# Slots of the second layer taken two by two, other orders in the opening and in the last step, and the last rows in halves

## What was changed

For iterations 36 to 63 `short_step` is replaced by `pair_step`. It takes two slots at a time, with `scores_t` ahead of `scores`, `pv` between the two slots, and the turns and one projection behind the second. The bank table has new entries for it. The last iterations become `last_step` and `last_rows`: the last job's rows go through turning, normalising, projection and residual in two halves, and its shift goes from GpSimd to VectorE. In the opening, the scaling and turning of job 3, one split of a weight half, `net_mods(1)` and some steps of the third iteration stand in another order.

```diff
+PAIR_BANKS = {"mB": 0, "q0": 2, "o0": 0, "o1": 1, "q1": 2, "mA": 0, "oT": 1, "V": 2, "TA": 0, "out": 1}
...
 tensor:
+            def pair_step(i):
+                for p in range(SLOTS // 2):
+                    scores_t(i - 1, 2 * p)
+                    scores(i, 2 * p)
+                    if p == 0:
+                        pv(i - 2, 3)
+                    else:
+                        pv(i - 1, p - 1)
+                    scores_t(i - 1, 2 * p + 1)
+                    scores(i, 2 * p + 1)
+                    if p == 0:
+                        max_turn(i - 1, 1)
+                        if on(i + 1):
+                            project_qk(i + 1, 0)
+                    if p == 1:
+                        o_turn(i - 2)
+                        if on(i + 1):
+                            project_qk(i + 1, 1)
+                    if p == 2:
+                        max_turn(i, 0)
+                        turn_attn(i - 2)
+                        if on(i + 1):
+                            project_v(i + 1)
+                    if p == 3:
+                        if on(i + 2):
+                            turnA(i + 2)
+                        project_out(i - 2)
...
+            def last_step():
+                j = JOBS - 1
+                scores_t(j, 0)
+                scores_t(j, 1)
+                pv(j - 1, 3)
+                max_turn(j, 1)
+                scores_t(j, 2)
+                scores_t(j, 3)
+                o_turn(j - 1)
+                pv(j, 0)
+                scores_t(j, 4)
+                scores_t(j, 5)
+                turn_attn(j - 1)
+                pv(j, 1)
+                scores_t(j, 6)
+                scores_t(j, 7)
+                pv(j, 2)
+                project_out_half(j - 1, 0)
+                pv(j, 3)
+                project_out_half(j - 1, 1)
...
+            def last_rows():
+                j = JOBS - 1
+                o_turn(j)
+                for tt in range(TT):
+                    wait(pe, n.o_normed, j, 1, tt + 1)
+                    for t in range(KT):
+                        last = turn(s_bank[tt][:, t * P:(t + 1) * P], attn[:, tt, t * P:(t + 1) * P])
+                    last.then_inc(n.a_turned, 1)
+                for tt in range(TT):
+                    wait(pe, n.a_low, j, 1, tt + 1)
+                    project_out_half(j, tt)
...
 vector:
+            def pair_step(i):
+                add_res(i - 3)
+                maxima(i, 0)
+                if on(i + 1):
+                    norm_lowA(i + 1)
+                maxima(i, 1)
+                sumsB(i - 3)
+                moments(i - 3, 1, n.msB, False)
+                maxima(i, 2)
+                if on(i + 1):
+                    qk1_lower(i + 1, 0)
+                maxima(i, 3)
+                norm_o(i - 2)
+                maxima(i, 4)
+                if on(i + 1):
+                    qk1_lower(i + 1, 1)
+                maxima(i, 5)
+                attn_low(i - 2)
+                maxima(i, 6)
+                gainB(i - 3)
+                maxima(i, 7)
...
 scalar:
+            def pair_step(i):
+                exps(i - 1, 0)
+                take_o(i - 2, 3)
+                exps(i - 1, 1)
+                take_m(i - 1, 1)
+                if on(i - 4, 1):
+                    scale_row(i - 4)
+                exps(i - 1, 2)
+                if on(i + 1):
+                    qk1_higher(i + 1, 0)
+                take_o(i - 1, 0)
+                exps(i - 1, 3)
+                exps(i - 1, 4)
+                if on(i + 1):
+                    qk1_higher(i + 1, 1)
+                take_o(i - 1, 1)
+                exps(i - 1, 5)
+                take_m(i, 0)
+                attn_high(i - 2)
+                exps(i - 1, 6)
+                take_o(i - 1, 2)
+                if on(i + 1):
+                    take_v(i + 1)
+                exps(i - 1, 7)
+                if on(i + 2):
+                    affineA(i + 2)
+                    norm_highA(i + 2)
...
 opening, tensor:
                     if sl == 0:
                         max_turn(0, 1)
+                    if sl == 1:
                         turnA(3)
...
 opening, vector:
+            net_mods(1)
             maxima(0, 0)
-            net_mods(1)
...
-            scaleA(3)
             second_step()
...
                     if sl == 0:
-                        low_half(1, 0)
+                        scaleA(3)
...
                     if sl == 3:
                         qk_lower(2, 0)
+                        low_half(1, 0)
```

More of the change, by code:

```diff
@@ L228, in bank_number @@
         def bank_number(j, name):
+            if name == "out" and j == JOBS - 2:
+                return 2
             if name == "q1" and j < OPENED:
                 return 1
+            if name in PAIR_BANKS and SHORT < j + (-1 if name == "V" else MADE_AFTER[name]) < JOBS:
+                return PAIR_BANKS[name]
             if name == "V":
@@ L381, in o_turn @@
                 for tt in range(TT):
-                    o = take_bank(j, f"o{tt}", n.o_normed, j + 1)
+                    o = take_bank(j, f"o{tt}", n.o_normed, j + 1 + (tt if j == JOBS - 1 else 0))
                     for g in range(4):
@@ L444, in project_out, with project_out_half @@
                     pe.wait_ge(w1_low, 3)
-                o = take_bank(j, "out", n.res_added, j + 1)
                 for tt in range(TT):
[L447 to L451, removed]
+                    project_out_half(j, tt)
+            def project_out_half(j, tt):
+                if j == JOBS - 2:
+                    wait(pe, n.a_low, j, 1, 1)
+                if j == JOBS - 1:
+                    o = t_bank[tt]
+                elif tt == 0:
+                    o = take_bank(j, "out", n.res_added, j + 1)
+                else:
+                    o = bank(j, "out")
+                at = 0 if j == JOBS - 1 else tt * D
+                c = slice(tt * P, (tt + 1) * P)
+                last = exact(o[:, at:at + D], [((ath[:, k, c], atl[:, k, c]),
+                                                         (w(wh[0], k, 768, 1024), w(wl[0], k, 768, 1024)))
+                                                        for k in range(KT)])
+                if tt == TT - 1 or j == JOBS - 1:
+                    last.then_inc(n.out_made, 1)
             def ffn_in(j, o, p, w_h, w_l, made):
@@ L578, in third_step @@
                         max_turn(2, 0)
+                    if sl == 5:
                         project_out(0)
@@ L672, in _ @@
                 long_step(i)
-            for i in range(SHORT, LAST_ITERATION + 1):
-                short_step(i)
+            short_step(SHORT)
+            for i in range(SHORT + 1, JOBS):
+                pair_step(i)
+            last_step()
+            last_rows()
         @block.vector
@@ L853, in last_scale_row, with last_rows @@
                      .then_inc(n.scaled_row, 1)
+            def last_rows():
+                j = JOBS - 1
+                first = bank_number(j, "o0")
+                for tt in range(TT):
+                    o = d_banks[:, first + tt, :].rearrange("p (h c) -> p h c", c=32)
+                    wait(dve, n.o_turned, j, 2, tt + 1)
+                    V.reciprocal(rc[:, tt * H:(tt + 1) * H], o[:, :, HD]).then_inc(n.rc_made, 1)
+                    wait(dve, n.rc_made, j, 1, tt + 1)
+                    V.scalar_tensor_tensor(out=attn[:, tt, :].rearrange("p (h c) -> p h c", c=HD), in0=o[:, :, 0:HD],
+                                           scalar=D ** -0.5,
+                                           in1=rc[:, tt * H:(tt + 1) * H].unsqueeze(2).broadcast_to([P, H, HD]),
+                                           op0=ALU.mult, op1=ALU.mult).then_inc(n.o_normed, 1)
+                add_res(j - 1)
+                for tt in range(TT):
+                    part = slice(tt * P, (tt + 1) * P)
+                    wait(dve, n.a_high, j, 1, tt + 1)
+                    V.tensor_tensor(atl[:, :, part], s_bank[tt][:, 0:KT * P].rearrange("p (t n) -> p t n", t=KT), ath[:, :, part].bitcast(F32),
+                                    ALU.subtract).then_inc(n.a_low, 1)
+                sumsB(j - 1)
+                moments(j - 1, 1, n.msB, False)
+                gainB(j - 1)
+                wait(dve, n.res_loaded, j, 16, 16)
+                wait(dve, n.scaledB, j - MIDS, 2, 2)
+                wait(dve, n.shifted, j - MIDS - B, 1, 1)
+                for tt in range(TT):
+                    wait(dve, n.out_made, j, 1, tt + 1)
+                    V.tensor_tensor(mid_of(j)[:, tt, :], t_bank[tt][:, 0:D], x_res[:, tt, :],
+                                    ALU.add).then_inc(n.res_added, 1)
+                    if tt == 0:
+                        wait(dve, n.rstdB, j - 1, 1, 1)
+                    wait(dve, n.res_added, j, 1, tt + 1)
+                    V.bn_stats(st6[1][:, tt, :], mid_of(j)[:, tt, :]).then_inc(n.msB, 1)
+                moments(j, 1, n.msB, False)
+                gainB(j)
+                wait(dve, n.gs_loaded[j % 2], (j - B) // 2, 16, 16)
```

(84 more changed lines are left out.)

## What the kernel has to compute

```python
nx = _ada_rmsnorm(x, time_emb, w_norm1, ...)            # layer 0
q, k, v = ...; q = q * c + _rotate_half(q) * si         # and k
probs = softmax(scores / sqrt(16)); attn = probs @ v
x = x + attn @ wo + bo
nx = _ada_rmsnorm(x, ...)
x = x + (gelu(nx @ w_gate) * (nx @ w_up)) @ w_down
...
h = _sln(hidden, w, ...)                                # layer 1: layer norm, gamma and beta from cond
qkv = (h @ Wqkv.T + bqkv)
att = softmax(energy) / D ** 0.5
out = (att @ v) @ Wp.T + bp
h1 = out + hidden
return _sln(h1, w, ...) + h1
```

## Baseline

| | before |
|---|---|
| median of 3 runs | 1821.05 us (1820.72 to 1821.67) |
| the profiled execution, its own time | 1818.08 us |
| its span | 1816.3 us |
| TensorE busy | 1768.9 us (97%) |
| VectorE busy | 1392.3 us (77%) |
| ScalarE busy | 1326.2 us (73%) |
| 1400 to 1500 us: TensorE, VectorE, ScalarE busy | 100.00, 85.87, 80.69 us |
| 45 to 90 us: TensorE busy, granted clock | 33.90 us, 0.81 |
| 90 to 135 us: TensorE busy, granted clock | 40.72 us, 0.89 |
| 1780 to 1816 us: TensorE busy, granted clock | 21.79 us, 0.87 |

### Profiler output for the unedited kernel

One profiled execution on the slowest core, in us unless ns is written; L12 is line 12 of the kernel. 1 busy time (PEld: TensorE's weight loads), 2 busy tenths in 40 slices (PEclk: granted clock), 3 DMA queues, 4 the chain that ended last, 5 costly groups with the idle time before them and its releaser, 6 DMA issues.

```text
span 1816.3 us, 45205 instructions
## 1 busy us (share of the span) xinstructions
PE 1768.9 (97%) x17232; PEld 1456.5 (80%) x17232; DVE 1392.3 (77%) x2529; ACT 1326.2 (73%) x2125; POOL 442.9 (24%) x387
## 2 busy tenths in 40 slices
PE   6799999999999999999999999999999999999996
PEld 6578888888888888888888888888777777777774
DVE  6787777777777777777777777666888888888886
ACT  3577777677767777777777677766878887878775
POOL 1313232323232323233332322100111111111112
PEclk9889999999999999999999999999999999999998
DMA  6522222222232223232222233222455555555452
GB/s 181 156 80 83 95 83 89 88 96 83 92 92 93 88 87 103 78 94 89 94 81 91 89 96 111 61 93 95 141 150 142 148 143 145 145 145 145 142 145 80
DMA packets 133591, 196.59 MB, mean 108 GB/s; under 512 B 21569, under 2 KB 57953, under 8 KB 132994
## 3 DMA queue, kind: packets, MB, share of 16 engines
q1 hardware_dynamic: 131858, 191.73, 35.4%
q10 hardware_dynamic: 1520, 1.97, 0.4%
HBM read 49.86 MB, written 25.23 MB: 41 GB/s over the span
## 4 chain that ended last, share of the span: by engine, by line
PE 94%; DVE 3%; issue 1%; DMA 1%; ACT 1%; POOL 0%; ACTq 0%; SPq 0%; POOLq 0%; DVEq 0%
PE d_banks L289 20%; PE d_banks L290 16%; PE d_banks L291 16%; PE o_bank L375 14%; PE s_pair L343 12%; PE d_banks L295 9%; PE t_pair L364 6%; DVE mx L740 1%; DMA x_in<-in_x 0%; ACT probs L1240 0%; DVE atl L865 0%; DVE qk_hl L891 0%; DVE qk_hl L900 0%; DMA stack<-qk_hl 0%; ACTq L1221 0%
## 5 line engine op out<-in xcount | busy, mean ns | idle before, releaser
L740 DVE TENSOR_REDUCE mx<-s_pair 128x4 f32<-128x1024 f32 x508 | 620.9, 1222 | 205.5 <-PE s_pair L343 201.4
L1240 ACT ACTIVATE probs<-t_pair 128x1024 f32<-128x1024 f32 x508 | 522.1, 1028 | 260.3 <-PE t_pair L364 254.1
L289 PE MATMUL d_banks<-nbh,wh 128*128 128x256 f32 x1024 | 299.0, 292 | 0.7 <-DVE qk_hl L900 0.7
L290 PE MATMUL d_banks<-nbh,wl 128*128 128x256 f32 x1024 | 288.0, 281 | 0.0
L291 PE MATMUL d_banks<-nbl,wh 128*128 128x256 f32 x1024 | 286.9, 280 | 0.0
L375 PE MATMUL o_bank<-probs,val 128*17 128x256 f32 x4096 | 274.0, 385 | 2.6 <-ACT probs L1240 2.6
L343 PE MATMUL s_pair<-stack 48*128 48x256 f32 x2032 | 257.8, 332 | 14.2 <-DVE mx L740 12.8
L343 PEld LDWEIGHTS s_pair<-stack 48*128 48x128 f32 x2032 | 152.8, 186 | 92.5 <-issue 34.8
L289 PEld LDWEIGHTS d_banks<-nbh,wh 128*128 128x128 f32 x1024 | 192.6, 188 | 32.8 <-issue 28.5
L364 PE MATMUL t_pair<-stack 49*128 49x256 f32 x2032 | 203.6, 278 | 0.7 <-ACT probs L1240 0.5
L290 PEld LDWEIGHTS d_banks<-nbh,wl 128*128 128x128 f32 x1024 | 192.7, 188 | 0.0
(11 more groups left out here) (142 smaller groups left out, 3758.0 us busy)
## 6 DMA issues: line engine op xcount, KB each, us to landing
stack<-qk_hl SPq DMA_DIRECT2D x753, 128.0 KB, 2.8
qk_sw<-qk SPq DMA_DIRECT2D x256, 64.0 KB, 2.0
x_in<-in_x SPq DMA_DIRECT2D x32, 256.0 KB, 3.2
x_res<-in_x SPq DMA_DIRECT2D x32, 256.0 KB, 2.6
mid<-x_rowed SPq DMA_DIRECT2D x32, 256.0 KB, 2.4
mid_n<-x_nrm SPq DMA_DIRECT2D x32, 256.0 KB, 3.3
x_in<-mid_n SPq DMA_DIRECT2D x32, 256.0 KB, 5.7
x_res<-mid SPq DMA_DIRECT2D x32, 256.0 KB, 5.1
```

The source lines that it names most:

```text
L289: mm(o, ah, bh, start=start and k == 0, stop=False, skip_group_check=True)
L290: mm(o, al, bh, start=False, stop=False, skip_group_check=True)
L740: V.tensor_reduce(mx[:, half, :, s::HALF].rearrange("p q c -> p c q"), pair[:, :, :].rearrange("p c (q k) -> p c q k", q=TT), AX_X, ALU.ma ...
L1240: A(probs[:, g % 2, :, h:h + 2, :].rearrange("p k j q -> p j k q"), pair[:, :, :].rearrange("p c (k q) -> p c k q", k=TT), ACT.Exp, scale= ...
```

## Timing with the edit

Change in run time: +0.93%.

The changed kernel takes 1838.18 us (median of 4 runs, 1836.64 to 1838.77) against 1820.88 us before (1819.67 to 1821.67): ratio 1.0093, 95% interval 1.0077 to 1.0109, so 17.3 us slower. The profiled execution took 1838.63 us, its span is 1836.8 us. This lies outside the predicted range.

The account below looks back on a forecast made before the run. TensorE was taken to bound the second layer. 1821 us, plus 10 us for 28 iterations each 0.35 us longer, minus 6.5 us from last step, last rows and opening, gave about 1824.5 us, range 1812 to 1834 us.

Parts of the forecast that it names:

- the sum of the new waits: Second layer's pair iterations: 0.75 us of waits against 0.4 us gained, 0.35 us longer, 28 times, plus 10 us.
- relief of 0.4 us: TensorE, second layer: fewer switches between kinds of matmul save 0.4 us over the four pairs of an iteration.
- Second scores: TensorE, each pair: 1.65 us of work but 1.77 us needed, 0.1 us waiting; 0.1 us added where VectorE is late.
- 0.25 us on ScalarE: Iteration's end: affineA and norm_highA, 1.76 us, run into the next; its second scores_t waits 0.25 us more for exps.
- The ends: Opening, last step and last rows: minus 6.5 us in all.
- the order of the last step: Last step: ScalarE idled 1.70 us ahead of one exps; the new order gives back about 2.5 us.
- rows in halves: Last rows: halves, with the shift off the way of the reciprocal root, give another 2.5 us.
- 1.5 us in the opening: Opening, where TensorE idles over 10 us: a gain of 1.5 us.
- strongest rival: Whole kernel: only 0.1 us per pair remains, cancelling the relief; ends give 6.5 us: 1814.5 us; faster by over 0.2%: 0.37.

## Looking back

### Why the prediction was wrong

The prediction had the direction, by a small margin (chances of 0.42 for slower, 0.37 for faster), and the first mechanism: in the second layer TensorE is the bound, the double slots relieve it a little, and the second scores of a pair then wait for the row maxima of the first. It forecast 1824.5 us (1812 to 1834) and 1838.2 us was measured, against 1820.9 us before. The step that failed is the sum of the new waits: it put 0.75 us of them against a relief of 0.4 us in each of 28 iterations, plus 10 us, and had no term for what a wait costs behind itself. An iteration grew by 0.93 us, from 18.32 to 19.25 us, and the part costs 26 us: with the iterations of before and the new opening and ending the kernel took 1810.6 us, ratio 0.9951 to before, where the whole change has 1.0093.

The main cause, outright: `pair_step` leaves only pv and two sets of scores, 1.65 us of TensorE's work, between the starts of two scores that share one pair of PSUM banks, while VectorE needs 1.22 us for a reduction that begins 0.44 us after the start of the scores at the earliest, and later where other work of VectorE stands before it. TensorE waits in every pair. With the row maxima taken over half of the keys, so that a reduction took 0.69 us, and every matmul left as it was, an iteration took 18.32 us instead of 19.25 us and the kernel 1810.0 us; the same cut in the kernel before moved its iteration only from 18.32 to 18.24 us (1814.4 us; one run each).

- **Relief of 0.4 us by fewer switches.** Right in size. From start to start, the eight turns of attention's output took 0.86 us instead of 1.02 us, the four of the inputs 0.41 us instead of 0.58 us, the single turn of the maxima 0.16 us instead of 0.24 us: 0.41 us. The size was partly luck: the only switch that the prediction had priced, that of the maxima, gave 0.08 us of it.
- **Second scores: 0.1 us of waiting in each pair, 0.1 us more where VectorE comes late.** Too small. The second scores came 0.14, 0.39, 0.14 and 0.08 us late, 0.75 us instead of 0.5 us. The large one is in the second pair, where VectorE's moments, the statistics of the last norm, ended 0.4 us after the scores were there; with the moments moved behind those maxima the iteration fell by 0.32 us and the kernel by 9 us.
- **What a wait costs behind itself.** This was the missing term, and the largest. Scores that had waited held the next instruction for 0.43 or 0.44 us instead of 0.33 us, in each of four pairs: 0.4 us an iteration, 11 us in all, never in the sum. It is the same 0.1 us behind a delay of 0.08 us and behind one of 0.39 us. With the short reductions the 0.33 us were back. The Trainium skill, page "TensorE: Matmul & The Clock Gate", section "Architectural detail: the array is 16× 32×32, not 1× 128×128", says that TensorE's queue can pull a weight load ahead of matmuls in flight. The trace agrees where the scores did not wait, their first load starting 0.11 us ahead of them; where they waited it started with them, as the last section shows.
- **0.25 us on ScalarE, where affineA and norm_highA run over into the next iteration.** Missed in place. They did run over, but the `exps` behind them ended 0.09 us before the second `scores_t` asked for them, since TensorE had become slower. With the short reductions that wait did show, as 0.12 us. Other waits took its place: ScalarE's copy of attention's output (`take_o`) waits for the turns of the job before (`o_turn`), these stood behind the late scores, and the third pair began 0.17 us late. The projection of the values started 0.15 us later behind the turns ahead of it than before; its bank is free only after VectorE's part of q and k. Putting `o_turn` between pv and the second `scores_t` made the second pair 4.96 us instead of 5.45 us, the iteration 18.79 us and the kernel 1822.2 us.
- **The sum.** 0.75 + 0.4 + 0.17 + 0.15 less 0.41 is 1.06 us, with 0.93 us measured. Starts averaged over 1400 to 1600 us close the gap to 0.01 us: three of the four projections took 0.09 us less in all (1.62 instead of 1.66 us, 1.59 instead of 1.62 us, 1.60 instead of 1.62 us), the relief is 0.43 us, and against the usual 0.34 us the delays are 0.72 us. The last iteration is outside this sum. It lost 2.1 us: in the profiled execution TensorE waited 0.86 and 1.54 us in it, and the granted clock fell to 0.87 and then 0.70 in windows of 4 us. The prediction counted it like the others.
- **The ends: 2.5 us by the order of the last step, 2.5 us by rows in halves, 1.5 us in the opening.** 6.5 us forecast, 8.5 us measured with the ends alone (7.1 us in the two profiled executions of the whole change and of before): 2.8 us in the last step up to its last exps, 1.3 us behind it, 2.9 us in the opening. The total was near in part by luck: rows in halves, with the shift on VectorE, were worth half of what I gave them, the opening twice. What in the opening gave it was not taken apart.

The prediction's strongest rival, in which VectorE and ScalarE come in time everywhere (1814.5 us), did not come about: they came late in more places than forecast. A repair is also not as simple as filling the gap. With all turns moved between pv and the second `scores_t`, no scores waited any more, yet the kernel took 1826.9 us (iteration 18.88 us), since three of the four projections then waited for VectorE, 0.72 us in all. The best kernel measured here that meets the whole computation is the one with the ends alone, 1810.6 us.

### What to carry to other kernels

Where one engine's result buffer has no second copy, the distance between two fills has a floor: the fill, the consumer's time, and the consumer's other work in its line. Here it was 0.44 + 1.22 + 0.05 us at the least, where the new order had 1.65 us of work. Work it out for every place in the schedule before moving work on the bound engine, and look at what a stall costs behind itself: 0.1 us here, for scores whose weights would else have been loaded under the matmuls ahead. Reordering a full engine shifts the moments at which it asks for its operands, so the orders of the engines that serve it may have to be laid out again with it. Here, with those orders left as they were, filling all gaps opened others.

### What the runs showed of the hardware

A short stall of TensorE can cost more than its length, and "busy" hides it. Weight loads of TensorE in the kernel after (start, duration):

```profile
1451.34 0.31 PEld L348 LDWEIGHTS s_pair<-stack 48*128 48x128 f32 x4
...
1453.49 0.30 PEld L348 LDWEIGHTS s_pair<-stack 48*128 48x128 f32 x4 [0.42 <-DVE mx L824]
```

The scores at 1451.45 us waited for nothing, and their first weights were loaded from 1451.34 us on, 0.11 us ahead, under the matmul before them. The scores at 1453.49 us waited for the maxima; their first load begins at 1453.49 us too, and the next instruction follows 0.43 us later instead of 0.33 us. From the start of the first load it is 0.44 us without a wait (1451.34 to 1451.78 us) and 0.43 us with one: what is lost is the 0.11 us in which the load ran under the matmul ahead.

Not every stall has this price. `scores_t` behind a projection load their first weights only at their own start even if they wait for nothing (both at 1451.11 us); in the third pair they waited for `exps`, and they and the scores behind them took 0.67 us as everywhere else. Projections that waited, with all turns moved, took 1.59 to 1.62 us to the next start, no more than without a wait.

In 1400 to 1500 us the kernel after shows TensorE 97.87% busy at full clock and 2% of idle, but runs 5% fewer matmuls than before. The Trainium skill, page "Perfetto Trace Analysis", section "Tensor Engine Instruction (MATMUL, LD_WEIGHTS)", says that the end times of TensorE's instructions are estimates; the trace agrees in that the sum of the idle, 2.1 us in 100, is less than half of the 5.1% by which the iteration grew. Starts, not busy shares, are what to compare.
